# First routing and gather as jobs of attention's last periods, and the last sums taken in two halves of the experts

## The edit

The routing and gather of quarter 0 (26 jobs) leave the block of experts and become jobs of attention's periods G (from slot 0), G + 1 and G + 2, in its job banks `m_ps`; the buffers and semaphores of the gather move to a class that both blocks use. Groups 1 and 3 use tiles of attention that are free by then (`odd`) as a second set. For the last two groups VectorE takes the place of GpSimd in the four subtract-and-scale instructions of the second normalisation. The block of experts now begins with the weight loads and the load of the first rows. Of each of the last quarter's eight sums, the half of experts 0 to 3 is computed as a "part" between the steps 232 to 253, with the residual added, and kept in SBUF; behind the last step only the half of experts 4 to 7 is left, whose rows of experts 4 to 6 are loaded in one transfer at step 251, while the last expert's rows are moved from SBUF to SBUF. The results are stored from where they are kept, without the two `cy` buffers.

```diff
+class Gather:
+        self.onehotT = [keep.sb("onehotT", [P, QB, DC, S], BF16), None]
...
+        for n in range(NQ * QC):
+            q, i = n // QC, n % QC
+            self.beside[(q + 1) * ST + 7 + 4 * i if q < NQ - 1 else steps].append(("sum", n, 0, 0))
+            if q == NQ - 1:
+                self.beside[steps - 24 + 3 * i].append(("part", n, 0, 0))
+        self.number, self.when = {}, {}
...
+    def of(self, name, g):
+        return self.odd[name] if g < QG and g % 2 else {"xg": self.xg, "xhi": self.xhi, "xlo": self.xlo, "gx": self.gx}[name]
+    def last_user(self, g):
+        return g - 2 if g < QG else g - 1
...
+    def load_group(self, sp, g):
+        if self.last_user(g) >= 0:
+            sp.wait_ge(self.gxlo_ready, (self.last_user(g) + 1) * GB)
+        sp.dma_start(self.of("xg", g)[:], self.xln_v[g]).then_inc(self.xg_loaded[g % 2], 16)
+    def store_group(self, sp, g):
+        for ch in range(DC):
+            sp.wait_ge(*self.end_of("x", g, 1, ch))
+        sp.dma_start(self.rows_in[g], self.of("gx", g)[:].rearrange("p e c b k -> p (e c b k)")).then_inc(self.gx_stored[g % 2], 16)
...
+        k_.odd = {"xg": xnT[:].rearrange("p c (n d) -> p (c n) d", d=D), "xhi": qx[:, 0].rearrange("p n t -> p (n t)").rearrange("p (b d) -> p b d", b=GB),
+                  "xlo": qx[:, 1].rearrange("p n t -> p (n t)").rearrange("p (b d) -> p b d", b=GB),
+                  "gx": kx[:].bitcast(F32).rearrange("p c n t -> p (c n t)").rearrange("p (e c b k) -> p e c b k", e=E, c=DC, b=GB)}
...
+        AT = ((G, 0), (G, 8),
+              (G, 10), (G + 1, 0), (G + 1, 1), (G + 1, 2), (G + 1, 3), (G + 1, 4),
+              (G + 1, 6), (G + 1, 8), (G + 1, 10), (G + 1, 10), (G + 1, 11), (G + 1, 13),
+              (G + 2, 0), (G + 2, 1), (G + 2, 2), (G + 2, 3), (G + 2, 4), (G + 2, 6),
+              (G + 2, 7), (G + 2, 8), (G + 2, 9), (G + 2, 10), (G + 2, 12), (G + 2, 14))
+        pieces = {(kind, g, n * 2 + ch): (kind, g, n, ch) for kind, g, n, ch in k_.beside[-1]}
+        jobs = sorted(jobs + [at + what for at, what in zip(AT, pieces)], key=lambda job: job[:2])
...
+                if (r, s) == (G, 1):
+                    sp.wait_ge(xln_stored, 16 * QG)
+                    sp.wait_ge(q_full, G * 2)
+                    for g in range(2):
+                        k_.load_group(sp, g)
+                if (r, s) in ((G + 1, 0), (G + 1, 8)):
+                    k_.load_group(sp, 2 if s == 0 else 3)
+                if (r, s) in ((G + 1, 3), (G + 1, 12), (G + 2, 4), (G + 2, 11)):
+                    k_.store_group(sp, ((G + 1, 3), (G + 1, 12), (G + 2, 4), (G + 2, 11)).index((r, s)))
...
+            def one_over(i, g, ready, link):
...
-                if s == 1 and 0 <= r - 3 < G:
+                if s == 1 and 0 <= r - 3 < G - 2:
...
+                if s == 1 and G - 2 <= r - 3 < G:
+                    one_over(1, r - 3, stats2_ready, rstd2_link)
+                if (r, s) in ((G, 6), (G, 13), (G + 1, 6), (G + 1, 13)):
+                    k_.split_lo(pool, (r - G) * 2 + (s > 6))
...
+                if (kind, g, i) in pieces:
+                    k_.product(pe, *pieces[kind, g, i], out)
...
+                if (r, s) in ((G, 4), (G, 12), (G + 1, 4), (G + 1, 11)):
+                    g = (r - G) * 2 + (s > 4)
+                    if g == 1:
+                        act.wait_ge(q_stored, 16 * STORES * G)
+                    k_.split_hi(act, g)
+                if (r, s) in ((G, 11), (G + 1, 5), (G + 1, 13), (G + 2, 7)):
+                    k_.hot_b(act, ((G, 11), (G + 1, 5), (G + 1, 13), (G + 2, 7)).index((r, s)))
...
+                if (r, s) == (G, 0):
+                    chain.link(nc.vector.memset(k_.ones[:], 1.0))
+                if r == G and 2 <= s <= 2 + K // 8:
+                    k_.rank_piece(chain, 0, s - 2)
+                if (r, s) in ((G, 9), (G + 1, 3), (G + 1, 11), (G + 2, 4)):
+                    k_.one_hot(dve, ((G, 9), (G + 1, 3), (G + 1, 11), (G + 2, 4)).index((r, s)))
+                if (r, s) == (G + 1, 1):
+                    k_.affinity_parts(dve, parts, 0)
+                if s == 2 and G - 2 <= r - 3 < G:
+                    g = r - 3
+                    dve.wait_ge(rstd2_link, g * 2 + 2)
+                    dve.wait_ge(xln_stored, g * 16)
+                    dve.wait_ge(xlnT_full, g * 2)
+                    for b in range(GB):
+                        nc.vector.tensor_scalar(xln[:, b, :], x2[:, b, :], mv[:, 1, b, 0:1], rstd[:, 1, b:b + 1],
+                                                ALU.subtract, ALU.mult).then_inc(xln_ready, 1)
...
+        LAST = (NQ - 1) * QC
+        def experts_of(j):
+            return (0, 1) if j < LAST else (0,) if j < LAST + QC else (1,)
+        def item_of(j):
+            return ("sum", j) if j < LAST else ("part", j) if j < LAST + QC else ("sum", j - QC)
+        def before(j):
+            return j - 1 if j <= LAST else j - 2
...
+        def crow_of(j, b, h):
+            if j < LAST + QC:
+                return crow[:, j % 2, b, h, :]
+            return stage[:].rearrange("p z c -> p (z c)")[:, ((j - LAST - QC) * CB + b) * D:((j - LAST - QC) * CB + b + 1) * D]
+        def partial_of(i):
+            if i < 4:
+                room = k_.gx[:].rearrange("p e c b k -> p (e c b k)")[:, i * CB * D:(i + 1) * CB * D]
+            elif i < 6:
+                room = k_.xg[:].rearrange("p b d -> p (b d)")[:, (i - 4) * CB * D:(i - 3) * CB * D]
+            else:
+                room = onehotT[0][:].rearrange("p b h s -> p (b h s)").bitcast(F32)[:, (i - 6) * CB * D:(i - 5) * CB * D]
+            return room.rearrange("p (b d) -> p b d", b=CB)
...
+                if j < LAST:
+                    sp.dma_start(crow[:, j % 2], rows_v[j]).then_inc(done, 16)
+                else:
+                    sp.dma_start(crow[:, j % 2, :, 0, :], rows_v[j][:, :, 0, :]).then_inc(done, 16)
...
+            def load_early():
+                sp.wait_ge(w_lo, halves * 3)
+                sp.wait_ge(yr_stored[0], 16 * GB * (NQ * E // 2))
+                sp.wait_ge(yr_stored[1], 16 * GB * (NQ * E // 2 - 1))
+                rows = rows_out.rearrange("(q b) (h e) k d -> q h (e k) b d", q=NQ, e=EC)[NQ - 1, 1]
+                sp.dma_start(stage[0:P - K].rearrange("p z (b d) -> p (z b) d", d=D), rows[0:P - K]).then_inc(early_loaded, 16)
+            def move_late():
+                q = NQ * E - 1
+                sp.wait_ge(y_act, q + 1)
+                sp.wait_ge(y_dve, q + 1)
+                for b in range(GB):
+                    sp.dma_start(stage[P - K:P].rearrange("p z (b d) -> p z b d", d=D)[:, :, b, :],
+                                 yr[b * K:(b + 1) * K, q % 2]).then_inc(late_loaded, 16)
             def store_sum(n):
...
-            for z in range(STAGES):
+            for z in range(3):
                 load_weights(z)
-            for g in range(QG):
-                load_group(g + 1)
-                store_group(g)
-                if g < 2:
-                    load_weights(STAGES + g)
             load_x(0)
+            for z in range(3, 6):
+                load_weights(z)
+            k_.load_group(sp, QG)
             for t in range(steps):
                 w, s = t // HALF + 2, t % HALF
...
+                first = when["part", LAST, 0, 0]
+                if t == first - 6:
+                    load_sum(LAST)
+                if t == first - 4:
+                    load_sum(LAST + 1)
+                if t == first - 3:
+                    store_sum(LAST - 1)
+                if t == steps - 5:
+                    load_early()
+            move_late()
...
-            for what in beside[-1]:
-                aside(*what)
...
+                for n in range(LAST, NQ * QC):
+                    if t == when["part", n, 0, 0] - 2:
+                        sum_hi(n)
...
+                    j, i = turn(kind, g), g - LAST
+                    if j == LAST:
+                        for last in (G - 1, G - 2):
+                            dve.wait_ge(*k_.stored(last))
...
+                    nc.vector.scalar_tensor_tensor(out=cy[:, j % 2] if j < LAST else partial_of(i),
+                                                   in0=bank[:].rearrange("p (b d) -> p b d", b=CB), scalar=c["tg"][:, 1:2],
+                                                   in1=cres[:, j % 2] if j < LAST + QC else partial_of(i),
+                                                   op0=ALU.mult, op1=ALU.add).then_inc(out, 1)
...
-            first, end = (NQ - 1) * QC, NQ * QC
+            first, end = NQ * QC, LAST + 2 * QC
             sum_lo(first)
-            for n in range(first, end):
-                if n + 1 < end:
-                    sum_lo(n + 1)
-                read("sum", n, 0, 0)
+            for j in range(first, end):
+                if j + 1 < end:
+                    sum_lo(j + 1)
+                read(*item_of(j), 0, 0)
...
```

More of the change, by code:

```diff
@@ L46 @@
 NT = SLOTS // 512
+NQ = 4
+QB = B // NQ
+QG = QB // GB
+ST = E * FC
+HALF = FC // 2
+RING = 3
+STAGES = 4
+CB = 2
```

(145 more changed lines are left out.)

401 lines of the change are left out of this document (226 added, 175 removed).

## The program it belongs to

```python
x: (64, 128, 256); 16 heads of 16; 8 experts, FF 1024, k = 128 / 8 * 2 = 32 rows of a sequence for each expert
def reference(...):
    x = x + tanh(g_xattn[0]) * attention(layernorm(x), ctx, mask, Wq, bq, ...)
    x = x + tanh(g_ffn[0]) * ffn(layernorm(x), gate_w, w_gate, w_up, w_down)

def ffn(x, ...):
    affinity = softmax(einsum('bsd,ed->bse', x, gate_w), axis=-1).transpose(0, 2, 1)
    gating, idx = top_k(affinity, k)                  # for each sequence and expert, the 32 best rows
    x_in = x[bidx, idx]                               # gather
    h = silu(x_in @ w_gate.T) * (x_in @ w_up.T)
    x_e = h @ w_down.T
    return zeros_like(x).at[bidx, idx].add(gating[..., None] * x_e)   # scatter and sum
```

## The kernel as it stood

| stretch, us | what runs | PE busy | DVE busy | ACT busy | POOL busy | granted clock |
|---|---|---|---|---|---|---|
| 100 to 600 | attention, full periods | 469.5 | 483.8 | 445.7 | 337.5 | 1.00 |
| 600 to 650 | attention, last full period | 41.5 | 47.2 | 40.9 | 19.8 | 0.89 |
| 700 to 740 | quarter 0: gather | 15.1 | 15.2 | 15.8 | 10.7 | 0.59 |
| 800 to 1800 | steps of the experts | 1000.0 | 744.5 | 425.6 | 169.1 | 1.00 |
| 1880 to 1914 | last sums | 16.4 | 19.3 | 13.7 | 4.4 | 0.55 |

### Profiler output for the unedited kernel

The page is one execution under the profiler, slowest core; times in us unless marked ns, Lnnn a source line. Parts: engine busy times, 40 slices in busy tenths (PEclk is TensorE's granted clock), DMA queues, the critical chain, the costliest instruction groups (busy, mean ns, idle before and its releaser), DMA issues.

```text
span 1914.2 us, 36504 instructions
## 1 busy us (share of the span) xinstructions
PE 1758.4 (92%) x11912; PEld 1504.6 (79%) x11912; DVE 1469.0 (77%) x4543; ACT 1051.9 (55%) x2232; POOL 631.2 (33%) x773
## 2 busy tenths in 40 slices
PE   4899999999998746999999999999999999999994
PEld 2677777777777635888888888888888888888883
DVE  1899999999999645777767877767877766777654
ACT  1888888888988533444443444443544433443323
POOL 6467666766675323012112212111221110120101
PEclk8999999999999757999999999999999999999996
DMA  7887988898887144344354465354465354463405
GB/s 210 229 231 223 252 261 233 230 250 260 233 238 201 53 164 154 124 148 169 122 166 165 155 208 194 122 176 160 159 215 183 110 176 149 151 211 128 145 21 192
DMA packets 237291, 343.32 MB, mean 179 GB/s; under 512 B 16816, under 2 KB 181808, under 8 KB 235056
## 3 DMA queue, kind: packets, MB, share of 16 engines
q1 hardware_dynamic: 237104, 340.99, 57.2%
HBM read 231.88 MB, written 109.05 MB: 178 GB/s over the span
## 4 chain that ended last, share of the span: by engine, by line
PE 60%; DMA 1%; POOL 1%; SPq 1%; ACT 1%; issue 0%; DVE 0%; DVEq 0%; ACTq 0%
PE e_y L984 6%; PE e_y L983 6%; PE e_y L982 6%; PE e_g L965 6%; PE e_g L966 6%; PE e_g L967 6%; PE e_u L965 6%; PE e_u L967 6%; PE e_u L966 6%; PE e_beside L1002 2%; PE e_beside L1024 2%; POOL e_xlo L1157 1%; SPq L905 0%; DMA y<-e_cy 0%; PE e_beside L1009 0%
## 5 line engine op out<-in xcount | busy, mean ns | idle before, releaser
L1130 ACT ACTIVATE e_hh<-e_g 128x512 f32<-128x512 f32 x256 | 153.1, 598 | 532.7 <-PE e_g L967 532.6
L1307 DVE TENSOR_TENSOR e_hh<-e_u,e_hh 128x512 f32<-128x512 f32 x256 | 176.7, 690 | 285.9 <-PE e_u L967 285.1
L535 ACT ACTIVATE a_prob<-a_negs,a_negmax 128x128 f32<-128x128 f32 x1024 | 327.0, 395 | 66.2 <-DVE a_negmax L613 64.9
L1151 POOL TENSOR_TENSOR e_xr<-e_xf,e_xr 128x256 fp32r<-128x256 f32 x128 | 110.9, 898 | 642.7 <-ACT e_xr L1053 642.7
L983 PE MATMUL e_y<-e_wlo,e_hhi 128*128 128x256 f32 x1024 | 289.7, 283 | 0.0
L984 PE MATMUL e_y<-e_whi,e_hlo 128*128 128x256 f32 x1024 | 289.5, 283 | 0.0
L982 PE MATMUL e_y<-e_whi,e_hhi 128*128 128x256 f32 x1024 | 288.5, 282 | 0.6 <-DVE e_hlo L1313 0.6
L1221 DVE TENSOR_TENSOR e_wlo<-e_stage,e_whi 128x1024 fp32r<-128x1024 f32 x192 | 244.0, 1272 | 4.8 <-ACT e_whi L1047 4.8
L613 DVE CUSTOM_DVE_ANT_0 a_negs<-a_score,a_far 128x128 f32<-128x128 f32 x1024 | 234.3, 285 | 0.0
L1047 ACT ACTIVATE e_whi<-e_stage 128x1024 fp32r<-128x1024 f32 x192 | 202.0, 1053 | 39.6 <-DMA e_stage<-wu 39.6
L965 PE MATMUL e_g<-e_xr,e_whi 128*128 128x512 f32 x512 | 204.8, 400 | 11.0 <-POOL e_xr L1151 11.0
(11 more groups left out here) (139 smaller groups left out, 3608.5 us busy)
## 6 DMA issues: line engine op xcount, KB each, us to landing
e_stage<-wg SPq DMA_DIRECT2D x64, 512.0 KB, 6.1
e_stage<-wu SPq DMA_DIRECT2D x64, 512.0 KB, 5.4
e_stage<-wd SPq DMA_DIRECT2D x64, 512.0 KB, 5.2
k_scratch<-a_kx SPq DMA_DIRECT2D x96, 256.0 KB, 5.0
q_scratch<-a_qx SPq DMA_DIRECT2D x96, 256.0 KB, 3.1
a_qs<-q_scratch SPq DMA_DIRECT2D x64, 384.0 KB, 5.5
a_kb<-k_scratch SPq DMA_DIRECT2D x128, 192.0 KB, 5.5
rows_in<-e_gx SPq DMA_DIRECT2D x16, 1024.0 KB, 4.4
```

What stands on the lines that cost most here:

```text
L535: end = nc.scalar.activation(prob[:, u % 4, h, :], negs[:, u % 2, h, :], ACT.Exp, scale=-1.0, bias=negmax[:, u % 2, h:h + 1])
L1307: nc.vector.tensor_tensor(hh[:, t % 2, :], u_ps[t % 2][:], hh[:, t % 2, :], ALU.mult).then_inc(hh_ready, 1)
```

## On the chip

The edit saved 2.4% of the run time.

The changed kernel took 1869.61 us (median of 4 runs, 1869.2 to 1871.61), beside 1915.04 us for the kernel before: a ratio of 0.9764, 95% interval 0.975 to 0.9779, or 45.4 us less. The profiled execution took 1869.2 us, its span is 1867.5 us, the mean granted clock 0.974.

What follows compares the result with a forecast made beforehand. No engine is full where the change acts: a serial chain bounds the seam, DVE period G, PE the steps. 1915 - 32 (seam) - 13 (last sums) = 1870 us, range 1855 to 1888 us.

Steps and rivals of the forecast that it cites:

- -32 us at the seam: Between attention and the first expert step: 48 us leave, 5 and 11 us come back inside attention, -32 us in all.
- -13 us for the last sums: Steps and tail of the experts: the tail loses 17 us, the half sums add 4 us, -13 us in all.
- 15 us have to stay at the seam: Start of the experts: loads of three weights and first rows (about 10 us) and their splits must stay, about 15 us.
- the last full period grows by 5 us: Attention's period G, bound by DVE (47.2 of 50 us): ranking, two copies and one one-hot lengthen it by some 5 us.
- the gather lengthens attention's tail by 14 us: Behind period G: four groups take PE 20 us, about half hides; with reads and one-hots 14 us on attention's tail.
- the normalisation gives back 3 us: Attention's tail: a normalisation that leaves POOL takes 3 us off the 14 us that the gather adds.
- 48 us leave, 16 us come back: Seam: 48 us of its 62.7 us serial chain leave; 5 us in period G and 11 us in attention's tail return.
- eight half sums add 4 us to the steps: Expert steps, bound by PE: a whole sum takes PE 0.95 us, so eight half sums add 4 us.
- the tail behind the last step shrinks by 17 us: After the last step: of 41.5 us, 24 us are left (move 4, eight items 14.4, first product and last store 5).
- the 26 jobs could hold up attention's own last jobs: Rival: waits in in-order queues lengthen attention's tail by more than the 61 us gained, about 1922 us; slower given 0.02.

## Looking back

### Why the prediction was right, and which of its terms were not

The prediction was 1870 us for a measured 1869.6 us, by a sum of -32 us at the seam (the stretch from attention's end to the first step of the experts) and -13 us for the last sums. Both totals held: with the sums as before and only the seam changed the kernel took 1881.9 us, so the seam is worth 33 us and the sums 12 us. Inside both the terms were off, by up to 3.8 us and in both directions, so that a total within 0.4 us is in part luck.

**The main cause.** Nearly three quarters of the gain are at the seam, and most of that is not overlap: the gather's own chain became shorter. With the gather moved behind attention, where nothing overlaps with it, the kernel took 1875.7 us and kept 39 of the 45 us, 21 of them neither the last sums nor the normalisation. Its four groups take 21.4 us from first to last product where the kernel before took 41.3 us. Runs that do or undo one part each give the following.

| part | how measured | us |
|---|---|---|
| second set of gather buffers, and stores that are not held up behind loads | gather behind attention, one set 1898.4 us, two sets 1875.7 us | -22.7 |
| last sums in two halves | seam alone 1881.9 us, whole change 1869.6 us | -12.2 |
| overlap of the gather with attention, with two sets | behind attention 1875.7 us, inside it 1869.6 us | -6.1 |
| normalisation of two groups on VectorE | alone in the kernel before 1909.8 us, beside 1915.5 us | -5.7 |
| what is left: the new place and the new order of loads, less the late stores of the run with one set | 1898.4 us beside 1915.5 - 12.2 - 5.7 us | +0.8 |

The parts add up to -45.9 us; the last line takes it that they simply add. The kernel before took 1914.65 us beside one half of these runs and 1915.49 us beside the other, so a line is sure to a microsecond or two. With one set, GpSimd's split of a group (3.3 us) waits for ScalarE's, ScalarE's for the products of the group before (4.1 us), and the next result for the store of the one before: 43.5 us for four groups where two sets take 21.4 us. But in that run two stores also stood 9.1 us in all behind loads in the DMA queue, which they do not in the kernel before, and the kernel before has 5.0 us of ScalarE's weight splits and some 3 us more of GpSimd's splits between its groups. So of the 22.7 us some 14 us are the second set by itself, and some 8 us of the gain come from taking the weights' splits out of the gather, which in the table the late stores cancel; both are estimates from the traces. The order of the parts matters too: the second set was measured with the gather behind attention, and one set inside attention was not run, where the second set and the overlap can be worth other shares of their 28.8 us.

**That 15 us have to stay at the seam** (three weights, the first rows, the splits): right, 14.6 us from the first load at 696.5 us to the first step at 711.1 us, of which 2.1 us pass until the rows' load is issued, the load takes 6.5 us, ScalarE's split 1.1 us and GpSimd's split 4.7 us.

**That the last full period grows by 5 us, since VectorE is full there**: too small. The ranking, two copies and a one-hot are 5.4 us of VectorE, as forecast, but the period grew by 8.8 us, from 34.3 to 43.1 us; the other 3.3 us are idle time of VectorE. In the same period TensorE's in-order queue stood 3.3 us at the first gather job, for a split of GpSimd that stood behind a division, which waited for transposes a few slots on. That this wait is the reason was read from the trace and not tried. The lower granted clock of that period (0.73 instead of 0.89) is not: with the ranking a period earlier the clock was 0.86, but the two periods together were only 1.2 us shorter, and the time did not move beyond noise (1868.7 us).

**That the gather lengthens attention's tail by 14 us, half of its TensorE time being hidden, and that the normalisation gives back 3 us**: together right within 3 us (from the last masked scores to the first load of the experts the tail grew by 8.7 us instead of 11, from 37.5 to 46.3 us), with the second term too small. With the gather behind attention and the normalisation on VectorE the affinities came 6.6 us sooner after the last masked scores than before, so the gather adds some 15 us. Alone in the kernel before, the normalisation on VectorE brought 5.7 us: the four instructions take 1.4 us instead of 4.8 us, and the last two groups both stand in the chain, where I had counted one. The Trainium skill ("GPSIMD Engine Reference", section "Engine selection") sends elementwise work on a tile to VectorE, and calls GpSimd about half as fast with two inputs and roughly line-rate with one. Its advice agrees with this trace; its figure for one input does not: a subtract-and-scale of 128x256 took 1.21 us on GpSimd and 0.35 to 0.42 us on VectorE.

**The seam's gain as "48 us leave, 16 us come back"**: right as a sum. 48.1 us left, and 8.8 + 8.7 = 17.5 us came back; that is 30.6 us, and the 32.7 us between the first steps of the two traces have in them the 2.1 us by which the execution of the changed kernel was ahead already. The prediction priced the gather inside attention by TensorE's time and did not ask what it would cost with two sets and no overlap. From the last affinities to the load of the first rows that is 33 us (673.0 to 706.3 us) instead of 56 us (680.5 to 736.2 us), and of these 33 us the jobs inside attention hide only 6 to 8. The first step begins at 711.1 us with the jobs inside attention and at 718.7 us with all of them behind it.

**That eight half sums add 4 us to the steps**: they add 3.8 us (0.48 us each); the steps grew by 5.3 us. The other 1.5 us are spread over them (a period of four steps with a sum takes 18.64 us instead of 18.56 us); their cause was not found. Of the steps' 5.3 us the prediction had 4.

**That the tail behind the last step shrinks by 17 us**: it shrank by 19.3 us. The move of the last rows took 4.4 us, as forecast, and an item of VectorE 0.88 + 0.74 us instead of 1.05 + 0.75 us. Of the gain, 3.7 us are the two result buffers alone: with a room for each result the kernel before took 1910.9 us. VectorE's wait of 5.2 us for a store had gone, but 2.6 us of it returned as waits for ScalarE's split. How the rest divides between the shorter way of the last rows and the halved work was not run.

**That the 26 jobs could hold up attention's own last jobs until all 61 us of the gain were lost (about 1922 us)**: the jobs did hold them up, by 8.8 us in the last full period and some 15 us behind it, far from 61 us. The 1922 us are not worked out: a loss of 61 us gives 1915 us, and no row stands for the 7 us more.

### What to carry to other kernels

Before a serial chain is spread over another stage, count what it takes by itself with a second set of its buffers and without the work of others in its gaps: here the whole change with the gather left in one piece behind attention kept 39 of 45 us, and the spreading added 6 us. Where a buffer is taken away or added, look at what the DMA queue then holds up: a store behind a load that waits is late, and so is the buffer that it frees. A job put into another stage's in-order queues is as late as the slowest operand on any engine; look at what stands ahead of its producer there. In a chain through idle engines, look for the elementwise step that is on the slow engine, and count how often it stands in the chain.

### What the runs showed of the hardware

TensorE's granted clock and the time went apart: in the last full period of attention the clock was 0.72 in the changed kernel and 0.86 with the ranking moved a period ahead, and attention's scores ended at the same 650.2 us; VectorE was busy for 43.9 and 44.4 of the 49 us there. GpSimd's split of the first expert's rows, the same four subtracts of 128x256, took 2.77 us in the kernel before and 4.73 us in the changed one. In the changed kernel VectorE's 128x1024 subtracts of the weights run in the same microseconds, in the kernel before they were over; the runs don't separate that from other causes.
